# One rotated image of the key rows, constants written from 128 partitions, and a reordered run-up in an attention and mixture-of-experts layer

**Profile.** The page is one execution under the profiler, slowest core; times in us unless marked ns, Lnnn a source line. Parts: engine busy times, 40 slices in busy tenths (PEclk is TensorE's granted clock), DMA queues, the critical chain, the costliest instruction groups (busy, mean ns, idle before and its releaser), DMA issues.

```text
span 1189.1 us, 25687 instructions
## 1 busy us (share of the span) xinstructions
PE 1028.8 (87%) x8503; PEld 740.8 (62%) x8503; DVE 730.5 (61%) x2098; ACT 732.3 (62%) x1317; POOL 606.0 (51%) x569
## 2 busy tenths in 40 slices
PE   4129899989989997998999899989898988999995
PEld 3016565756656565665656566666565557999985
DVE  6257567758767775876786587668665464333332
ACT  2016677777778677778777777878797512333332
POOL 3148345655954775495478549646333220444441
PEclk9999899999999999999899899989999999999998
DMA  5979999998999899999989999999994251666656
GB/s 113 266 246 311 298 324 324 299 319 289 320 311 341 269 330 301 321 305 312 329 277 330 300 351 287 317 313 306 313 293 150 86 152 63 203 203 203 202 178 226
DMA packets 335430, 317.45 MB, mean 267 GB/s; under 512 B 22163, under 2 KB 307412, under 8 KB 335156
## 3 DMA queue, kind: packets, MB, share of 16 engines
q1 hardware_dynamic: 321202, 300.39, 79.7%
q0 software_dynamic: 4544, 9.38, 2.2%
q10 hardware_dynamic: 9554, 6.04, 2.1%
HBM read 206.98 MB, written 110.75 MB: 267 GB/s over the span
## 4 chain that ended last, share of the span: by engine, by line
PE 48%; DMA 19%; SPq 12%; DVE 11%; issue 6%; ACT 2%; ACTq 1%; POOL 1%; DVEq 0%; POOLq 0%
PE ps L580 31%; DMA winc<-skewed 9%; PE ps L702 9%; DMA skewed<-stage 5%; PE ps L583 5%; DVE score L1326 3%; SPq L350 3%; DVE stage L1315 3%; SPq L359 2%; SPq L344 2%; SPq L355 1%; PE ps L722 1%; SPq L440 1%; DMA skewed<-winc 1%; DMA pT<-expert_rows 1%
## 5 line engine op out<-in xcount | busy, mean ns | idle before, releaser
L1135 POOL TENSOR_TENSOR mask_t<-mask_sb,D_sb 128x512 f32<-128x512 f32 x256 | 263.1, 1049 | 344.3 <-DVE stage L1315 322.2
L1326 DVE CUSTOM_DVE_ANT_0 score<-ps,winc 128x512 f32<-128x512 f32 x512 | 331.3, 686 | 118.3 <-PE ps L583 97.4
L998 ACT ACTIVATE score<-score,low 128x512 f32<-128x512 f32 x512 | 342.6, 723 | 61.4 <-DVE low L1326 60.2
L992 ACT ACTIVATE pT<-ps 128x512 f32<-128x512 f32 x512 | 279.3, 596 | 138.0 <-PE ps L702 136.4
L702 PE MATMUL ps<-id_sb,score 128*128 128x128 f32 x2048 | 279.4, 281 | 10.1 <-ACT pT L992 10.0
L702 PEld LDWEIGHTS ps<-id_sb,score 128*128 128x128 f32 x2048 | 243.2, 148 | 12.8 <-issue 10.7
L1315 DVE TENSOR_TENSOR stage<-ps,mask_t 128x512 f32<-128x512 f32 x256 | 166.4, 685 | 65.4 <-DMA skewed<-stage 50.0
L580 PE MATMUL ps<-pT 128*128 128x128 f32 (+1 forms) x940 | 161.0, 328 | 7.8 <-DMA pT<-in_wpq 7.0
L583 PE MATMUL ps<-id_sb,winp 128*128 128x128 f32 x792 | 167.7, 297 | 0.0
L580 PEld LDWEIGHTS ps<-pT 128*128 128x128 f32 x940 | 145.0, 191 | 20.1 <-DMA pT<-in_wpq 7.0
L580 PE MATMUL ps<-k_rows,q_rows 64*128 64x192 bf16 (+3 forms) x1024 | 103.9, 281 | 52.4 <-DVE low L1326 25.9
(11 more groups left out here) (191 smaller groups left out, 1043.6 us busy)
## 6 DMA issues: line engine op xcount, KB each, us to landing
skewed<-stage SPq DMA_DIRECT2D x256, 256.0 KB, 5.6
winp<-skewed SPq DMA_DIRECT2D x128, 512.0 KB, 5.7
winc<-skewed SPq DMA_DIRECT2D x128, 512.0 KB, 7.5
pT<-in_w_cat SPq DMA_DIRECT2D x39, 576.0 KB, 4.0
k_rows<-qk_rows SPq DMA_DIRECT2D x64, 224.0 KB, 4.0
qk_rows<-part SPq DMA_DIRECT2D x22, 384.0 KB
q_rows<-qk_rows SPq DMA_DIRECT2D x32, 256.0 KB, 3.4
qk_rows<-part SPq DMA_DIRECT2D x22, 256.0 KB
```

The source lines that it names most:

```text
L992: act.activation(pT[:, u % NPT, :, i * P:(i + 1) * P], ps[:, PT_BANK + o % 2, :].rearrange("p (n q) -> p n q", n=NB), ACT.Copy).then_inc(p ...
L998: act.activation(score[:, o % NS, :], score[:, o % NS, :], ACT.Exp, scale=-1.0, bias=low[:, o % NS:o % NS + 1]).then_inc(exps, 1)
L1135: pool.tensor_tensor(mask_t[:, raw_count(u, side) % 4, :, :], mask_sb[:, :].unsqueeze(1).to_broadcast([P, NB, P]), D_sb[:, n % 2, side, :, ...
L1326: dve.tensor_tensor_reduce(score[:, o % NS, :], ps[:, ring_bank("s", o), :], winc[:, w0:w0 + T], -1.0, 3.0e38, ALU.add, ALU.min, low[:, o ...
```

**Old kernel.**

- time, median of three (lowest to highest): 1185.39 us (1184.03 to 1186.63)
- profiled execution, own time / span: 1190.89 us / 1189.1 us
- PE, DVE, ACT, POOL busy: 1028.8, 730.5, 732.3, 606.0 us
- granted TensorE clock, mean: 0.968
- DMA moved: 317.45 MB in 335430 packets
- first `score` on DVE: 88.39 us

**Task.**

```python
h = _layernorm(x) * (1 + ca) + sa
Q, K, V = heads(h @ Wq.T + bq), heads(h @ Wk.T + bk), heads(h @ Wv.T + bv)
rel_pos = clip(k - q + 64, 0, 127)
scores = (Q @ K.T + take(Q @ pos_key.T, rel_pos) + take(K @ pos_query.T, clip(q - k + 64, 0, 127)).T) * scale
x = x + ga * ((softmax(scores) @ V) merged @ Wo.T + bo)
h = _layernorm(x) * (1 + cb) + sb
x = x + gb * (shared_ffn(h) + sum over the top 2 of 8 experts of weight * ffn(h))
```

**Change tried.** The k rows have one image. Its columns are keys rotated by 64 (key 64 first, keys 0 to 63 last), since the projection of k is written to PSUM in two pieces; a read-back brings 512 columns, and VectorE copies 384 of them behind, with end rows swapped by a multiplier and an addend for each partition (`fill_keys`, once for four heads, in bf16). The constant rows of the images are spread over 128 partitions, and each partition writes one piece of 2 KB in place of broadcast writes from 8. Raw products of pairs 0 and 1 run before the first scores, those of pairs 2 and 3 in the first two slots of the scores. Batch 1 is loaded and normalised in the run-up on VectorE; x of batches 2 to 7 loads from the ACT queue behind the clearing of gaps, which does not wait for the read-back any more. The loads for later stages go to slot 4, the padding rows of the expert slots behind the scores. A memset of `winp` is dropped, `x_all` lies elsewhere in `pT`.

```diff
-K_END_ROWS = 30, 31, 38
+K_END_ROWS = (30, 31, 38), (39, 46, 47)
...
+def raws_at(u):
+    if u < 0:
+        return [((u + 4) // 2, u % 2)] if u >= -4 else []
+    if u < 2:
+        return [(u + 2, side) for side in range(2)]
+    return [(u // 2 + PLEAD, u % 2)] if u // 2 + PLEAD < NPAIR else []
+
+
 def ring_order():
     seq = []
     for u in range(-H, NH + H):
@@ -80,8 +88,8 @@
             k, i = u // 2, 2 * (u % 2) + half
             if 0 <= k < NPAIR:
                 seq += [("s", score_count(2 * k + a, i)) for a in range(2)]
-            if half == 0 and 0 <= k + PLEAD < NPAIR:
-                seq += [("r", raw_count(2 * (k + PLEAD) + a, u % 2)) for a in range(2)]
+            if half == 0:
+                seq += [("r", raw_count(2 * kr + a, side)) for kr, side in raws_at(u) for a in range(2)]
...
-        qk_img = dram("qk_rows", [3, 2 * H, HROWS, T], BF16).ap()
+        qk_img = dram("qk_rows", [2, 2 * H, HROWS, T], BF16).ap()
...
-        k_rows = sb("k_rows", [P, RPAIRS, 2, KW], BF16)
+        k_rows = sb("k_rows", [P, RPAIRS, 2 * KW], BF16)
...
         def write_k_parts(eng, i):
             j, step, count = ROWS_OF_PART[1][i]
-            for img in (1, 2):
-                dst = bass.AP(qk_img.tensor, img * IMG + j * T, [[ROW_STEP * T, P], [step * T, count], [1, T]])
-                eng.dma_start(dst, part[i][:, 1, :].unsqueeze(1).to_broadcast([P, count, T])).then_inc(parts_out, 16)
+            dst = bass.AP(qk_img.tensor, IMG + j * T, [[ROW_STEP * T, P], [step * T, count], [1, T]])
+            eng.dma_start(dst, part[i][:, 1, :].unsqueeze(1).to_broadcast([P, count, T])).then_inc(parts_out, 16)
...
         def write_k_ends(eng, i):
-            dst = bass.AP(qk_img.tensor, IMG + K_END_ROWS[i] * T, [[IMG, 2], [HROWS * T, 2 * H], [1, T]])
+            first, second = K_END_ROWS[0][i], K_END_ROWS[1][i]
+            dst = bass.AP(qk_img.tensor, IMG + first * T, [[(second - first) * T, 2], [HROWS * T, 2 * H], [1, T]])
             eng.dma_start(dst, e_part[i][4 * H:P, :]).then_inc(parts_out, 16)
...
+            sp.dma_start(x_all[:, NB:2 * NB, :], x[1].rearrange("(n p) c -> p n c", p=P)).then_inc(second_in, 16)
...
-            sp.wait_ge(img_fixed, 16 * 6)
             for i in range(3):
                 sp.wait_ge(first_parts, i + 1)
                 write_q_parts(sp, i)
+            sp.wait_ge(img_fixed, 16 * 2)
             sp.wait_ge(tab_out, 16 * 6)
-            sp.wait_ge(tab_zeroed, 16 * 4)
+            sp.wait_ge(tab_zeroed, 16 * 2)
...
             def later_loads():
-                for b in range(1, B):
-                    sp.dma_start(x_all[:, b * NB:(b + 1) * NB, :], x[b].rearrange("(n p) c -> p n c", p=P)).then_inc(xall_in, 16)
...
-                sp.dma_start(slots_dram[E * REGION:SLOTS_DRAM, :].rearrange("(a b) w -> a (b w)", a=P),
-                             pads[E * TR:PADS * P, :].rearrange("(a b) w -> a (b w)", a=P)).then_inc(dummies_out, 16)
...
-                sp.dma_start(q_rows[:, g0:g0 + 2, :], qk_img[0, h0:h0 + QG].rearrange("(g a) r t -> (a r) g t", a=2)).then_inc(done, 16)
-                for seg in range(2):
-                    k0 = SPAN * (1 - seg)
-                    sp.dma_start(k_rows[:, g0:g0 + 2, seg, :],
-                                 qk_img[2 - seg, h0:h0 + QG, :, k0:k0 + KW].rearrange("(g a) r t -> (a r) g t", a=2)).then_inc(done, 16)
+                for dst, img in ((q_rows, 0), (k_rows, 1)):
+                    sp.dma_start(dst[:, g0:g0 + 2, 0:T], qk_img[img, h0:h0 + QG].rearrange("(g a) r t -> (a r) g t", a=2)).then_inc(done, 16)
...
-                if 0 <= k + PLEAD < NPAIR:
+                for kr, side in raws_at(u):
                     for a in range(2):
-                        write_skewed(2 * (k + PLEAD) + a, u % 2)
+                        write_skewed(2 * kr + a, side)
...
                 if u == -9:
                     stack(0)
                     stack(1)
+                if u == 4:
                     later_loads()
...
+                if k == 0:
+                    mm(o, w_in[:, 0, :], hT[:, :]).then_inc(aux_ps, 1)
+                else:
+                    mm(o[:, 0:KW], w_in[:, 1, :], hT[:, SPAN:T])
+                    mm(o[:, KW:T], w_in[:, 1, :], hT[:, 0:SPAN]).then_inc(aux_ps, 1)
...
+                pe.wait_ge(k_whole, heads[0] // QG + 1)
...
-                            mm(ps[:, bank, 0:cut], q, k_rows[lo:hi, k % RPAIRS, 1, 0:cut], True, False)
+                            mm(ps[:, bank, 0:cut], q, k_rows[lo:hi, k % RPAIRS, KW:KW + cut], True, False)
                         else:
-                            mm(ps[:, bank, cut:T], q, k_rows[lo:hi, k % RPAIRS, 0, cut - SPAN:KW], False, False)
+                            mm(ps[:, bank, cut:T], q, k_rows[lo:hi, k % RPAIRS, cut - SPAN:KW], False, False)
...
-            for i in range(3):
-                act.activation(q_rows[0:2 * D, i, :], fixed_sb[:, i:i + 1].to_broadcast([2 * D, T]), ACT.Copy).then_inc(rows_fixed, 1)
+            for c0, t0, t1 in ((0, 0, T), (2, 0, KW), (4, KW, T)):
+                i = min(c0, 2)
+                act.activation(q_rows[:, i:i + 2, t0:t1], fixed_sb[:, c0:c0 + 2].unsqueeze(2).to_broadcast([P, 2, t1 - t0]),
+                               ACT.Copy).then_inc(rows_fixed, 1)
...
-            for j in range(2):
-                for i in range(3):
-                    dst = bass.AP(qk_img.tensor, i * IMG + (NP + j) * T, [[ROW_STEP * T, D], [HROWS * T, H], [1, T]])
-                    act.dma_start(dst, q_rows[D * j:D * (j + 1), i:i + 1, :].to_broadcast([D, H, T])).then_inc(img_fixed, 16)
-                for k in range(2):
-                    dst = bass.AP(tab_img.tensor, k * H * HROWS * P + (NP + j) * P, [[ROW_STEP * P, D], [HROWS * P, H], [1, P]])
-                    act.dma_start(dst, q_rows[D * j:D * (j + 1), 3:4, 0:P].to_broadcast([D, H, P])).then_inc(tab_zeroed, 16)
-            act.wait_ge(img_fixed, 16 * 6)
+            for k in range(2):
+                dst = bass.AP(qk_img.tensor, k * IMG + NP * T, [[ROW_STEP * T, P], [1, 2 * T]])
+                act.dma_start(dst, q_rows[:, 2 * k:2 * k + 2, :].rearrange("p j t -> p (j t)")).then_inc(img_fixed, 16)
+                dst = bass.AP(tab_img.tensor, k * H * HROWS * P + NP * P, [[ROW_STEP * P, P], [1, 2 * P]])
+                act.dma_start(dst, q_rows[:, 4, 0:2 * P]).then_inc(tab_zeroed, 16)
+            act.wait_ge(zero_set, 1)
+            clear_gaps(0)
+            clear_gaps(1)
             for i in range(2):
                 act.wait_ge(first_parts, 4 + i)
                 write_k_parts(act, i)
             act.wait_ge(qk_parts, 1)
             write_k_parts(act, 2)
-            act.wait_ge(zero_set, 1)
-            clear_gaps(0)
-            clear_gaps(1)
-            act.wait_ge(stacked[1], stack_count(1))
+            act.wait_ge(ln1_stats, 2)
+            ln1(NB, 2 * NB, 1)
             for s in range(2, SK):
                 clear_gaps(s)
             act.dma_start(bass.AP(skew_dram, SK * 8 * P * WIN, [[1, P]]), winc[0:1, 0:P]).then_inc(gaps_zeroed, 16)
+            for b in range(2, B):
+                act.dma_start(x_all[:, b * NB:(b + 1) * NB, :], x[b].rearrange("(n p) c -> p n c", p=P)).then_inc(xall_in, 16)
...
-            pool.memset(winp[:, :, :, :], 0.0)
...
+                dve.memset(e_f[6 * H:P, KW:T], 0.0).then_inc(e_cut, 1)
...
+            def fill_keys(g):
+                g0 = 2 * (g % RING)
+                dve.wait_ge(stacked[g % RING], stack_count(g))
+                dve.tensor_scalar(k_rows[:, g0:g0 + 2, T:2 * KW], k_rows[:, g0:g0 + 2, 0:2 * KW - T],
+                                  fixed_sb[:, 6:7], fixed_sb[:, 7:8], ALU.mult, ALU.add).then_inc(k_whole, 1)
...
+                        if u % QG == 0 and 0 <= u // QG + 1 < NG:
+                            fill_keys(u // QG + 1)
+                    if half == 0:
+                        for kr, side in raws_at(u):
+                            make_skewed(2 * kr, side)
+                            make_skewed(2 * kr + 1, side)
+                if -2 <= u < B - 4:
+                    ln1_of(u + 4)
...
+            ln1_of(1)
...
+            dve.wait_ge(ln1_rstd, 4)
+            for t in range(NB):
+                last = dve.tensor_scalar(xn[:, t, :], x_all[:, NB + t, :], mv_all[:, NB + t, 0:1], rstd_all[:, NB + t:NB + t + 1],
+                                         ALU.subtract, ALU.mult)
+            last.then_inc(xn_done, 1)
...
-    spare = ROW_STEP * (np.arange(2 * D) % D) + NP + np.arange(2 * D) // D
+    spare = [ROW_STEP * (r % D) + NP + j for j in range(2)]
+    row = r % HROWS
+    q_ones, first_ones, second_ones = sum(K_END_ROWS, ()), Q_END_ROWS[1], Q_END_ROWS[0]
+    fixed = [np.isin(s, ones) for ones in (q_ones, first_ones, second_ones) for s in spare]
+    fixed += [~np.isin(row, sum(Q_END_ROWS, ()) + K_END_ROWS[1]), np.isin(row, second_ones)]
```

(84 more changed lines are left out.)

**Effect.** The kernel now needs 2.2% more time.

The kernel after took 1211.55 us (median; 1209.57 to 1213.03), the kernel before 1186.01 us beside it: a ratio of 1.0216 (95% interval 1.0193 to 1.0238). The change made the kernel slower by 25.5 us, where 37 us less were forecast. The profiled execution has a span of 1207.5 us at a mean granted clock of 0.956. Of the two executions that were profiled, the one of the kernel before was 4.9 us longer than its median and the one of the kernel after 2.0 us shorter, so what is read from these two traces adds up to 18.4 us and not to 25.5.

The account below looks back on a forecast made before the run. It took transfers to bound the attention (DMA engines busy 0.97 of the time), TensorE close behind: 1185.4 - 22 (transfers) - 18 (run-up) + 3 (fill) = 1148 us, 8 times in 10 between 1128 and 1168 us.

Parts of the forecast that it names:

- Transfers are the limit; one image is worth 22 us: Attention: transfers bound it; some 36 us less transfer time, counted at 60% as the chain also runs through TensorE: minus 22 us.
- The run-up gives 18 us: Run-up: constants' write about 7 us less, clearing of gaps 9, third pair's stage 2: minus 18 us.
- The fill costs 3 us, since it is issued early, on an engine that is busy 70% of the time: Attention: 33 us of VectorE over 32 groups, issued before scores need it, VectorE busy 423 of 600 us: plus 3 us.
- Slower, at about 1200 us, if the fills delay the scores by 33 us and the clock falls: Attention: fills or crowded first two slots delay scores, TensorE holds the stage, clock below 0.96: about 1200 us; chance 0.03.

**Why the prediction was wrong.**

The main cause is double, and both halves are pieces of the change that the forecast of 1148 us (minus 37.4) took for nearly free: the VectorE copy that fills the second half of the key rows (the fill) costs about 32 us, and the write of the key end rows, in its new shape, costs about 31 us. Without them the change is what was forecast: with each write of end rows given as two and the fill on ScalarE, the kernel took 1148.58 us. That it agrees to within 1 us is in part luck, since the terms were right to a few us only.

- **"Transfers are the limit; one image is worth 22 us": right.** The kernel before with the second image's writes and read-backs left out took 22.6 us less. The forecast had counted 60% of 36 us of transfer time, TensorE being close to full; the run bears it out: the pair of heads beside the bursts of transfers got shorter (heads 6 and 7 of a batch, from 13.5 to 11.9 us), while five of the eight pairs stayed within 0.3 us.
- **"The run-up gives 18 us": right as a net.** The first score came 28.5 us earlier, and batch 0 took 10.2 us more for its heads, most of it (7.4 us) in its first pair, whose slots now hold the raw products of pairs 2 and 3: 18.3 us. The size is in part luck. The slow write of end rows is in it (split, the first score came 3.5 us earlier and batch 0 took 4.6 us less), and so is a share of the image's saving (with the second image left out of the kernel before, 2.2 and 4.9 us), and the two nearly cancel.
- **"The fill costs 3 us, since it is issued early, on an engine that is busy 70% of the time": wrong, this step failed.** Its own work was overrated (1.03 us a piece; most took 0.47 to 0.91 us). What was missing is the hold by GpSimd. In the first slot of batches 2 to 6 GpSimd started a row of three instructions 0.05 to 0.18 us before the fill, and the fill took 3.95 to 4.08 us in place of 0.7. The scores of that pair stand behind it in VectorE's order. In batch 4 TensorE waited 4.30 us for them, and its granted clock was at 0.50 to 521 us, 4 us into the work that followed, while eight transposes took 1.91 us in place of 1.04. The pair of heads 0 and 1 went from 12.4 to 18.3 us, five times: 29.6 us. The fill alone, added to the kernel before on a tile that nothing reads, cost 25.8 us; leaving it out of the kernel after gave back 32.7, and moving it to ScalarE 32.4 (with the writes of end rows already split). That it was "issued before the scores need it" is true of the scores that read the keys, four heads later; it says nothing of the scores next in line on the same engine.
- In batch 1 the fill of the first slot began 0.16 us before GpSimd's instruction; it took 0.47 us, and GpSimd's took 2.06 in place of 1.89. There the one that started second took longer, as in the five slots above. Both forms of the fill show the hold: 27 fills of the kernel after ended 0.21 to 0.23 us after a GpSimd instruction did, and with the addend given as a second tensor the same interval was 0.81 or 0.82 us in 29. The holds differ in length: the five long holds lasted through three instructions of GpSimd, while in other slots the fill came in after the first (at 202.2 us it took 0.89 us, and GpSimd's next instruction 1.17 in place of 1.05). Why the five had to wait for all three is open, and what the two engines hold each other by was not shown.
- **The write of the end rows was not in the sum at all: the second step that failed, a term put at nothing.** The forecast counted packets and bytes, and here neither changed: three writes of 64 rows a batch, before and after. Their shape changed. Before, the two parts of a k write were a whole image apart, that is 32 times the stride of the next dimension, so its 64 rows lay at one even distance; now the two parts are rows 9 or 15 apart, as in the q writes of both kernels. Behind these writes the packets of 1 KB show about 2.2 busy DMA engines for 7.5 us (some 350 packets, of q and k), before for 4 (some 175, of q). The sync queue's transfers of `stage`, which come next in the queue, landed after 7.35 us in place of 6.04 in batch 4, the six issues themselves took 8.0 us in place of 5.4, and the pair of heads 8 and 9 went from 16.6 to 19.7 us. With each k write given as two of 32 rows the pair fell to 15.4 us, and the kernel got 30.6 us faster. That the shape is the cause rests on this run and on the counts; by what rule it is, was not shown.
- **Together:** minus 18.3 for the run-up, minus 22.6 for the transfers, plus 32.4 for the fill and plus 30.6 for the end rows make plus 22.1, of 25.5 us measured. The remaining 3.4 us are not settled; the terms come from different kernels and overlap, as said of the run-up.
- **"Slower, at about 1200 us, if the fills delay the scores by 33 us and the clock falls": this rival came nearest.** Its size for the fill was right (32 us), and the granted clock between 300 and 900 us did fall, from 0.96 to 0.94, though the way was five long holds and not 32 full fills. That its time came near is in part luck: it left out both the transfers' gain of 22.6 us and the loss of 30.6 us at the end rows. It had a chance of 0.03, which was far too little for an instruction added ahead of the scores on VectorE, with only 8% of spare time on TensorE.

What stays open: the engines that a transfer uses are inferred from the rate of packets and from the split, not recorded one by one; how much of the transfers' 22.6 us is the queue's time for issuing them was not run apart; nor was how much of the 5.9 us in a held pair is the hold and how much the clock. An estimate for the last, from the windows of batch 4: the hold is 3.3 us, and TensorE worked some 4.7 us (517.2 to about 521.9) at a granted clock of 0.50 to 0.55, which loses about 2.3.

**What to carry to other kernels.**

When work moves to an engine with time to spare, look at what stands behind it in that engine's order, and, for VectorE, at what GpSimd does at that moment; the mean busy share answers neither. When a transfer's target is laid out anew, compare the access pattern itself, dimension by dimension, and not only its packets: here writes of 64 rows of 1 KB, with an outermost dimension of 2 for rows 9 or 15 apart, went at the rate of about 2.2 of 16 DMA engines, and the transfer behind them landed after 7.35 us in place of 6.04. A change with several parts that loses is worth taking apart, since two fixes of a few lines turned 1211.6 us into 1148.6.

**What the runs showed of the hardware that was not expected.**

- A 768-element bf16 instruction of VectorE took 0.47 us with GpSimd idle (at 71.0 us), and 3.95 to 4.08 us when the first of three GpSimd instructions in a row started 0.05 to 0.18 us before it; it was held through all three. On ScalarE the same work took 1.01 to 1.03 us every time.
- Of a hold, the end is the sharp sign: the VectorE instruction ended 0.21 to 0.23 us after GpSimd's in 27 of 32 cases of one trace, whatever the length of the hold.
- During 4.3 us without a matmul (512.9 to 517.2 us) TensorE's granted clock fell from 1.00 to 0.52 (mean of 515 to 517 us), and it stayed at 0.50 to 521 us, also while matmuls were running again.
- Six writes of 64 packets of 1 KB drained for 7.5 us at the rate of about 2.2 of 16 DMA engines; for 3 us of it (561.5 to 564.5 us) the transfers moved 54 GB/s, in a kernel that moves 281 GB/s on average between 300 and 900 us.
